# Logits of the last layer kept in HBM and transposed in the combine stage, with its product as three fp32r products of split operands

## The edit

Dispatch copies each unit's logits from PSUM to SBUF on ScalarE, right after the unit's exponentials, and SyncE stores them in HBM (512 KB a unit). TensorE waits for this copy, where it waited for the exponentials, before it takes the score buffer again. Combine loads 1024 KB a tile from HBM and puts its 16 squares of logits into place as 16 transposes, in place of 24 matmuls. Its product takes both operands as a rounded part and a rest, with three fp32r matmuls for each of 16 experts. The rounded part of a transposed quarter is written by ScalarE and the rest by VectorE, where each of them copied two quarters out of four. The experts' results are split at the stage's start (GpSimd does the second sequence's rest). The product of tile i is cut after 13 of its 16 experts, and the first two quarters of tile i+1 are transposed there. The setup's tiles are given back before combine.

```diff
@@ soft_dispatch_stage
+        logits = [mem.sb(f"logits{i}", [P, S]) for i in range(2)]
...
+                def store_logits(g):
+                    for u in range(NU):
+                        b, e = divmod(u, EG)
+                        wait(sp, logits_copied, g * NU + u + 1)
+                        sp.sem_inc(absorbed_sp, 1)
+                        dst = logits_d[b * QT:(b + 1) * QT, :, bass.ds(g * EG + e, 1), :].rearrange("i p a t -> p i (a t)")
+                        sp.dma_start(dst, logits[u % 2][:, :].rearrange("p (i t) -> p i t", t=P)).then_inc(logits_out[u % 2], 16)
...
-                        wait(pe, exp_done, it * NU + max(u - 1, 0))
+                        wait(pe, logits_copied, it * NU + max(u - 1, 0))
...
+                    def copy_logits(u):
+                        wait(act, logits_out[u % 2], 16 * (it * (NU // 2) + u // 2))
+                        nc.scalar.activation(logits[u % 2][:, :], score[u % 2][:, :], ACT.Copy).then_inc(logits_copied, 1)
...
                     exps(0)
+                    copy_logits(0)
                     for u in range(NU):
                         if u + 1 < NU:
                             exps(u + 1)
+                            copy_logits(u + 1)
                         copy_half(act, it, u, 1)
@@ soft_combine_stage
+            @block.sync
+            def _(sp):
+                for i in range(NT):
+                    wait(sp, score_done, i - 1)
+                    sp.dma_start(logits[i % 2][:, :, :], logits_d[i]).then_inc(logits_in[i % 2], 16)
...
                 def scores(i, j):
-                    pe.wait_ge(xs_ready, i * 2 + 2)
+                    pe.wait_ge(logits_in[j], (i - j) * 8 + 16)
                     wait(pe, exp_done, i)
-                    for c in range(NQ):
-                        pairs = [(xp[:, k, :], mp[:, k, c * BANK:(c + 1) * BANK])
-                                 for k in range(DK) for xp, mp in split_products((xs[j], mu_n))]
-                        for n, (xp, mp) in enumerate(pairs):
-                            last = nc.tensor.matmul(score[:, c * BANK:(c + 1) * BANK], xp, mp,
-                                                    start=(n == 0), stop=(n == len(pairs) - 1))
+                    for e in range(SE):
+                        last = nc.tensor.transpose(score[:, e * SS:(e + 1) * SS], logits[j][:, e, :], ident[:, :])
...
-                    for e in range(SE):
-                        last = nc.tensor.matmul(obank[j][:, 0:D], probsT[j][:, e, :], results[:, b, e, :],
-                                                start=(e == 0), stop=(e == SE - 1))
+                    for e in range(first, end):
+                        for n, (pp, rp) in enumerate(split_products((probsT[j], parts))):
+                            last = nc.tensor.matmul(obank[j][:, 0:D], pp[:, e, :], rp[:, b, e, :],
+                                                    start=(e == 0 and n == 0), stop=(e == SE - 1 and n == 2))
...
                 def step(i, j, b):
                     scores(i + 1, 1 - j)
-                    product(i, j, b)
-                    transposes(i + 1, 1 - j)
+                    product(i, j, b, 0, EARLY)
+                    transposes(i + 1, 1 - j, 0)
+                    product(i, j, b, EARLY, SE)
+                    transposes(i + 1, 1 - j, 1)
...
-                    if not last:
-                        take_columns(i + 1, 1 - j)
-                    if not first:
-                        finish(i - 1, 1 - j)
                     dve.wait_ge(exp_done, i + 1)
                     v.reciprocal(rinv[:, j:j + 1], rsum[:, j:j + 1]).then_inc(rinv_done, 1)
-                    for q in range(0, NQ, 2):
-                        copy_quarter(dve, i, j, q)
+                    for q in range(NQ):
+                        if q == 2 and not first:
+                            finish(i - 1, 1 - j)
+                        dve.wait_ge(quarter_rounded, i * NQ + q + 1)
+                        v.tensor_tensor(columns(1, j, q), banked(q), columns(0, j, q), ALU.subtract).then_inc(quarter_split, 1)
...
-                    for q in range(1, NQ, 2):
-                        copy_quarter(act, i, j, q)
+                    for q in range(NQ):
+                        act.wait_ge(quarter_done, i * NQ + q + 1)
+                        nc.scalar.activation(columns(0, j, q), banked(q), ACT.Copy).then_inc(quarter_rounded, 1)
+
+                for b in range(B):
+                    nc.scalar.activation(parts[0][:, b, :, :], results[:, b, :, :], ACT.Copy).then_inc(results_rounded, 1)
```

More of the change, by code:

```diff
@@ L2254, in _, with soft_dispatch_stage @@
                 transpose_rows(nc, pe, unit, bank, ident, unit_ready, transposed, split)
-def soft_dispatch_stage(nc, rows, xT, mu_n, results, ident, w1_d, b1_d, w2_d, b2_d):
+def soft_dispatch_stage(nc, rows, xT, mu_n, results, ident, w1_d, b1_d, w2_d, b2_d, logits_d):
     NU = B * EG
@@ L2288, in soft_dispatch_stage @@
         names = ("weights_in mu_ready score_done max_done exp_done rinv_done probs_done half_done item_done "
-                 "in_copied gelu_done out_copied absorbed_sp").split()
+                 "in_copied gelu_done out_copied absorbed_sp logits_copied").split()
         (weights_in, mu_ready, score_done, max_done, exp_done, rinv_done, probs_done, half_done, item_done,
-         in_copied, gelu_done, out_copied, absorbed_sp) = (mem.sem(n) for n in names)
+         in_copied, gelu_done, out_copied, absorbed_sp, logits_copied) = (mem.sem(n) for n in names)
+        logits_out = [mem.sem(f"logits_out{i}") for i in range(2)]
         half_copied = [mem.sem(f"half_copied{i}") for i in range(2)]
@@ L2308, in load @@
                                  b2_d[bass.ds(g, 1), 0, :, :].rearrange("a e n -> (a e n)").partition_broadcast(P)).then_inc(weights_in, 16)
+                def store_logits(g):
[5 more added lines that the diff above has]
+                        sp.dma_start(dst, logits[u % 2][:, :].rearrange("p (i t) -> p i t", t=P)).then_inc(logits_out[u % 2], 16)
                 load(0)
+                store_logits(0)
                 with sp.Fori(1, NEG) as g:
@@ L2316, in _ @@
                     load(g)
+                    store_logits(g)
+                for out in logits_out:
+                    sp.wait_ge(out, 16 * NEG * NU // 2)
             @block.tensor
@@ L2479, in _, with soft_combine_stage @@
                 run(act, group)
-def soft_combine_stage(nc, x_sb, xT, mu_n, results, ident):
+def soft_combine_stage(nc, x_sb, results, ident, logits_d):
     NQ = ES // BANK
@@ L2486, in soft_combine_stage @@
         mem = Memory(nc, ctx, "comb2")
-        xs = [[mem.sb(f"xs{i}{j}", [P, DK, P], F32R) for j in range(2)] for i in range(2)]
+        logits = [mem.sb(f"logits{i}", [P, SE, P]) for i in range(2)]
         probs = mem.sb("probs", [P, ES])
-        probsT = [mem.sb(f"probsT{i}", [P, SE, P]) for i in range(2)]
+        probsT = [[mem.sb(f"probsT{i}{part}", [P, SE, P], F32R) for part in range(2)] for i in range(2)]
+        parts = [mem.sb(f"parts{part}", [P, B, SE, D], F32R) for part in range(2)]
         nmax, rsum, rinv = (mem.sb(n, [P, 2]) for n in ("nmax", "rsum", "rinv"))
@@ L2493, in soft_combine_stage @@
         obank = [mem.ps(f"obank{i}", [P, BANK]) for i in range(2)]
-        names = "xs_ready score_done max_done exp_done rinv_done quarter_done out_done x_added".split()
-        xs_ready, score_done, max_done, exp_done, rinv_done, quarter_done, out_done, x_added = (mem.sem(n) for n in names)
-        quarter_copied = [mem.sem(f"quarter_copied{i}") for i in range(2)]
-        with nc.Block() as block:
+        names = "score_done max_done exp_done rinv_done quarter_done out_done x_added quarter_rounded quarter_split results_rounded".split()
+        logits_in = [mem.sem(f"logits_in{i}") for i in range(2)]
+        (score_done, max_done, exp_done, rinv_done, quarter_done, out_done, x_added, quarter_rounded, quarter_split,
+         results_rounded) = (mem.sem(n) for n in names)
+        results_split = [mem.sem(f"results_split{b}") for b in range(B)]
+        EARLY = SE - 3
+        with nc.Block() as block:
+            @block.sync
[3 more added lines that the diff above has]
+                    sp.dma_start(logits[i % 2][:, :, :], logits_d[i]).then_inc(logits_in[i % 2], 16)
             @block.tensor
@@ L2501, in scores, with transposes @@
                 def scores(i, j):
-                    pe.wait_ge(xs_ready, i * 2 + 2)
+                    pe.wait_ge(logits_in[j], (i - j) * 8 + 16)
                     wait(pe, exp_done, i)
-                    for c in range(NQ):
-                        pairs = [(xp[:, k, :], mp[:, k, c * BANK:(c + 1) * BANK])
-                                 for k in range(DK) for xp, mp in split_products((xs[j], mu_n))]
-                        for n, (xp, mp) in enumerate(pairs):
-                            last = nc.tensor.matmul(score[:, c * BANK:(c + 1) * BANK], xp, mp,
```

(82 more changed lines are left out.)

## What the kernel has to compute

```python
logits = jnp.einsum('bnd,des->bnes', x_n, mu_n)
dispatch = jax.nn.softmax(logits, axis=1)                              # over tokens
combine = jax.nn.softmax(logits.reshape(B, N, E * S), axis=-1)         # over slots
slot_in = jnp.einsum('bnd,bnes->besd', x_ln, dispatch)
h = jax.nn.gelu(jnp.einsum('besd,edh->besh', slot_in, W1) + b1[None, :, None, :], approximate=False)
slot_out = jnp.einsum('besh,ehd->besd', h, W2) + b2[None, :, None, :]
out = jnp.einsum('bsd,bns->bnd', slot_out.reshape(B, E * S, D), combine)
```

## Where the time went without the edit

| what | before |
|---|---|
| time, median of 3 (lowest to highest) | 3372.32 us (3370.8 to 3374.8) |
| the profiled execution: its own time, its span | 3370.61 us, 3368.7 us |
| mean granted clock of TensorE | 0.93 |
| TensorE, VectorE, ScalarE busy | 2852.0, 2180.7, 1595.6 us |
| dispatch, first logits to first work of combine | 2791.3 to 3110.6 us |
| combine, first work to its last addition | 3110.6 to 3360.5 us |
| a load of 1024 KB (`ffn_w_in`), issue to landing | 6.1 us |
| 2860 to 2990 us (in dispatch): TensorE busy, granted clock | 114.01 of 130 us, 0.92 |
| 3200 to 3350 us (in combine): TensorE busy, granted clock | 144.64 of 150 us, 1.00 |

### One profiled run, no edit

One profiled execution on the slowest core, in us unless ns is written; L12 is line 12 of the kernel. 1 busy time (PEld: TensorE's weight loads), 2 busy tenths in 40 slices (PEclk: granted clock), 3 DMA queues, 4 the chain that ended last, 5 costly groups with the idle time before them and its releaser, 6 DMA issues. The chain is left out here.

```text
span 3368.7 us, 49569 instructions
## 1 busy us (share of the span) xinstructions
PE 2852.0 (85%) x15984; PEld 2250.0 (67%) x15984; DVE 2180.7 (65%) x3776; ACT 1595.6 (47%) x3218; POOL 1348.0 (40%) x1262
## 2 busy tenths in 40 slices
PE   6898988998998549962599999999999828889998
PEld 5666666766766438962478888887888715555787
DVE  5666666656566337646589999999999683332232
ACT  4444444434344124422377787777777612322221
POOL 3645655556455120022056666666666520000000
PEclk9999999999999669986799999999999958898999
DMA  4000000000000133311233233333233210000000
GB/s 142 1 7 7 15 7 4 19 7 1 13 1 1 75 112 123 124 46 55 76 113 120 94 120 122 97 117 122 96 118 100 82 53 13 13 16 8 1 0 25
DMA packets 132968, 191.07 MB, mean 57 GB/s; under 512 B 11616, under 2 KB 103776, under 8 KB 129888
## 3 DMA queue, kind: packets, MB, share of 16 engines
q1 hardware_dynamic: 129632, 179.46, 16.2%
q0 software_dynamic: 3072, 8.39, 0.8%
HBM read 161.60 MB, written 26.21 MB: 56 GB/s over the span
## 5 line engine op out<-in xcount | busy, mean ns | idle before, releaser
L759 POOL TENSOR_TENSOR attn_probs<-attn_probs,attn_rinv 128x1024 f32<-128x1024 f32 (+6 forms) x256 | 356.0, 1397 | 309.9 <-DVE attn_rinv L609 300.7
L687 ACT ACTIVATE attn_probs<-attn_score,attn_nmax 128x1024 f32<-128x1024 f32 (+6 forms) x256 | 213.7, 835 | 241.1 <-DVE attn_nmax L604 234.8
L502 PE MATMUL attn_score<-attn_kT,attn_qT 128*128 128x512 f32 (+3 forms) x1248 | 308.8, 377 | 16.5 <-ACT attn_probs L687 16.1
L483 PE MATMUL attn_bank<-attn_pT,attn_V 128*128 128x512 f32 (+3 forms) x832 | 317.7, 534 | 0.9 <-ACT attn_pT L564 0.9
L751 POOL TENSOR_TENSOR attn_rs<-attn_raw,attn_in_rope 64x512 f32<-64x512 f32 x160 | 239.0, 1494 | 189.5 <-ACT attn_raw L664 183.3
L1826 ACT ACTIVATE ssm_decay<-ssm_decay,ssm_tab 128x128 f32<-128x128 f32 x1024 | 312.2, 392 | 0.0
L512 PE MATMUL attn_tbank<-main_ident,attn_probs 128*128 128x128 f32 x1376 | 204.0, 281 | 84.5 <-DVE attn_pT L562 66.9
L483 PEld LDWEIGHTS attn_bank<-attn_pT,attn_V 128*128 128x128 f32 x832 | 159.5, 196 | 151.5 <-issue 130.8
L502 PEld LDWEIGHTS attn_score<-attn_kT,attn_qT 128*128 128x128 f32 x1248 | 217.1, 190 | 54.6 <-issue 10.4
L1743 PE MATMUL ssm_ybank<-ssm_wout,ssm_yg 128*128 128x256 f32 x1024 | 244.1, 381 | 3.7 <-issue 3.6
L1698 PE MATMUL ssm_gbank<-mamba_xT,ssm_wg 128*128 128x256 f32 x1536 | 234.6, 301 | 8.5 <-DVE ssm_gate L1900 8.5
(11 more groups left out here) (280 smaller groups left out, 6156.3 us busy)
## 6 DMA issues: line engine op xcount, KB each, us to landing
ssm_decay<-sums_rows SPq DMA_DIRECT2D x128, 512.0 KB, 3.8
ssm_eacb<-decay_rows SPq DMA_DIRECT2D x224, 128.0 KB, 3.2
ffn_w_in<-moe_w_dram SPq DMA_DIRECT2D x16, 1024.0 KB, 6.1
moe_in<-disp_zeros SPq DMA_DIRECT2D x4, 1280.0 KB, 8.5
ffn_rows<-moe_in SPq DMA_DIRECT2D x8, 640.0 KB, 7.0
moe_out<-ffn_result SPq DMA_DIRECT2D x8, 640.0 KB, 6.3
values_rows<-attn_oT SPq DMA_DIRECT2D x16, 256.0 KB, 3.2
attn_V<-values_rows SPq DMA_DIRECT2D x8, 512.0 KB, 3.3
```

The costliest lines, as they stand in the source:

```text
L483: last = nc.tensor.matmul(out[:, q0:], V[b][:, j, :], pT[c][:, j, q0:], start=(j == 0), stop=(j == nb - 1))
L502: last = nc.tensor.matmul(score[u % 2][:, c0:c1], qp[:, i * P:(i + 1) * P], kp[:, c0:c1], start=(n == 0), stop=(n == 2))
L687: nc.scalar.activation(probs[u % NP][:, 0:keys_of(i)], score[u % 2][:, 0:keys_of(i)], ACT.Exp, bias=nmax[:, u % NP:u % NP + 1], scale=1.0, ...
L759: nc.gpsimd.tensor_tensor(row, row, rinv[:, u % NP:u % NP + 1].broadcast_to([P, keys_of(i)]), ALU.mult)\
```

## Expected

TensorE was taken to bound combine. Steps 43 us shorter in all and perhaps 3 us at the start give about 46 us, and dispatch gives back 10: 3372 - 46 + 10 = 3336 us, range 3319 to 3356 us.

## On the chip

Run time went down by 2.2%.

| what | after |
|---|---|
| time, median of 4 (lowest to highest) | 3296.04 us (3290.91 to 3298.29) |
| the kernel before, in the same comparison | 3371.56 us |
| ratio to the kernel before | 0.9775, 95% interval 0.9755 to 0.9796 |
| the profiled execution: its own time, its span | 3298.29 us, 3296.5 us |
| mean granted clock of TensorE | 0.925 |

The kernel is 75.5 us faster, and the two traces say where. Combine lasted 249.9 us and now lasts 173.4 us, 76.5 us less. Dispatch lasted 319.3 us and now lasts 319.1 us. The layers ahead of it, whose code is the same, ended 4.4 us later in this execution; that is not the change's.

A forecast was written before the change was run, and what follows sets the result against it.

The forecast's parts named there:

- TensorE bounds combine: In combine, TensorE is busy for 144.64 of 150 us at full clock; the chain of waits repeats every 14.88 us.
- The product gains nothing: In combine's step, 48 fp32r matmuls at 152 ns take about 7.3 us, where 32 fp32 halves took 6.92.
- The 16 that replace them: In combine, 16 transposes replace the logits' 24 matmuls and take about 2.2 us: 3.3 us less a tile.
- A step comes to 12.0 us: In combine, with smaller gaps, a step falls from 14.88 to 12.0 us; over 15 steps 43 us less.
- The new split of ScalarE and VectorE work should hide: In combine, the cut product leaves over 1 us of TensorE work between transposes sharing a bank, hiding the split.
- the first load stands against the old first logits: At combine's start, the 6.1 us load stands against a first logits stretch of the old kernel that was as long.
- perhaps 3 us more: At combine's start, the shorter logits of tile 1 save this; with the steps about 46 us together.
- 0.3 us for each of 32 units, 10 us: In dispatch, the copy delays freeing the score buffer: about 3.7 us against 3.8 us of TensorE work, costing 10 us.
- The half copy behind it on ScalarE: In dispatch, the half copy that follows the new 1.1 us logits copy on ScalarE comes late.
- The stores and loads: In dispatch, stores of 512 KB should hide behind units of 10 us; combine's starting load was put at 6.1 us.

## Afterwards

### Why the direction was right and the gain was sized too small

The kernel was forecast at 3336 us and took 3296.04 us. The main cause of the gain is the logits of combine. Before, each of 16 tiles computed them again with 24 fp32r matmuls of 512 columns, 5.47 us of TensorE work in a stage that TensorE bounds; now the stored logits are put into place by 16 transposes in about 1.8 us. A step, from one tile's product to the next one's, fell by 5.09 us: about 3.7 us by the logits, 1.2 us by the product, whose operands are now split (6.92 to 5.74 us), and 0.2 us in the transposes and waits. With the stored logits and the cut product but the old fp32 product, the kernel took 3303.05 us and a step 10.41 us where it was 14.88 us, so most of the gain is there already. With the split product and its cut but the old logits it took 3351.88 us, 18 us less than before; that kernel multiplied the second sequence by the first one's results, in as many matmuls.

Point by point:

- "TensorE bounds combine" held. In every variant TensorE's work is most of the chain of waits of combine, and sixteen more matmuls a tile made a step 1.45 us longer.
- "The product gains nothing", as the 48 fp32r matmuls that replace 32 fp32 halves of 6.92 us "are about 7.3 us": this step failed, and it is the largest error. The product takes 5.74 us, 120 ns a matmul; with 64 matmuls it took 7.76 us, 121 ns each. The forecast divided 1.82 us by 12, from the start of one run of matmuls in the state-space layer (1900.70 us) to the start of the next. The record of that run begins while TensorE was still on two fp32 matmuls of 512 columns, recorded from 1900.14 to 1901.26 us. The weight loads of the kernel before, in the same place, fit that (start us, us, engine, line, operation, idle before it):

```profile
1900.14 1.12 PE L1735 MATMUL ssm_sbank<-ssm_xw,mamba_bnat 128*128 128x512 f32 x2
...
1900.67 0.19 PEld L1698 LDWEIGHTS ssm_gbank<-mamba_xT,ssm_wg 128*128 128x128 f32 x1 [0.24 <-issue]
1901.10 1.37 PEld L1698 LDWEIGHTS ssm_gbank<-mamba_xT,ssm_wg 128*128 128x128 f32 x11 [0.24 <-issue]
1902.40 0.74 PEld L1743 LDWEIGHTS ssm_ybank<-ssm_wout,ssm_yg 128*128 128x128 f32 x4
```

  The first load stands alone, with 0.43 us to the second. The other eleven lie (1.37 - 0.19) / 10 = 118 ns apart, and from the first of them to the first load of the next run it is 1.30 / 11 = 118 ns as well. So the pace can't be read here from how far the starts of two runs lie apart; the right one stood in the trace, beside the row that was used. It is 1.56 us a step, 22 us over 14 steps.
- "The 16 that replace them", the transposes in place of the logits' matmuls, "take about 2.2 us": they take 1.75 us at pace, 109 ns each. The 1.09 us for eight in the old chain of waits reached to the point where the next logits' work took the chain over; in runs without a wait eight take 0.87 us. That was 0.4 us a step too much, about 6 us.
- "A step comes to 12.0 us": it is 9.79 us on average. Beside the two terms above, 2.25 us of transposes and gaps stood where the forecast left 2.5 us.
- "The new split of ScalarE and VectorE work should hide" was nearly right. With the fp32 product eight transposes take 0.87 us, with the split one 1.09 and 1.16 us, so 0.5 us a step is waiting that the split brought. The softmax's maximum and exponentials (2.29 and 2.16 us) end at 3198.36 us, when the shorter product's first 39 matmuls are about done (the transposes behind them start at 3198.49 us), and the fourth quarter waits 0.18 us for a subtraction (timeline of the kernel after; start us, us, engine, line, operation, idle before it):

```profile
3198.17 0.19 ACT L2638 ACTIVATION_READ_ACCUMULATOR comb_probs<-comb_score,comb_nmax 128x1 f32 x1
...
3201.15 0.42 PEld L2544 LDWEIGHTS comb_tbank<-main_ident,comb_probs 128*128 128x128 f32 x4 [0.18 <-DVE comb_probsT L2617]
```

  With a fourth product for each expert, which gives those waits work, both fell back to 0.87 us. With the product uncut, the rounding and the subtraction put 1.3 us on the chain of every step and the kernel took 3306.04 us, so the cut is worth about 10.8 us.
- At the start of combine, the first load stands against the old first logits, and the shorter logits of the second tile save "perhaps 3 us more": 23.8 us from the stage's first work to its first product became 20.3 us. The number held, but in part by luck. The load took 4.74 us and not 6.1 us, and the old first logits 8.22 us, not about as long as a load of 6.1 us. Behind the load come the first 16 transposes, which took 3.69 us, at a granted clock of 0.50 (1.2 GHz) after TensorE had waited for the load; the forecast named none of this, and 4.74 + 3.69 us came out near the old 8.22 us. The second tile's logits took 2.80 us instead of 6.67 us, 3.9 us less, and the two sets of transposes between, with the rounding and subtraction that they wait for, gave back 0.7 us.
- "0.3 us for each of 32 units, 10 us", which dispatch was to lose as the copy delays the score buffer: this step failed. The copy and store alone, with the old combine, gave a ratio of 1.000 (0.9991 to 1.001). The mechanism was read right but its budget was short. Between the end of a unit's logits and the next use of the same score buffer lie the next unit's matmuls (2.90 us) and two sets of eight transposes (0.85 us and 0.79 us, start to start), one set more than a unit's pace of about 3.8 us holds. That makes 4.5 us against a chain of 3.55 us (maximum, exponentials, copy), not 3.8 us against 3.7 us. The half copy behind it on ScalarE did come late, as forecast: it starts 0.81 us behind the end of the exponentials, where it started right behind them, and TensorE waited no longer for it.
- The stores and loads hid as forecast: 3.2 us for 512 KB and 4.8 us for 1024 KB, from issue to landing.

The sum closes to within a microsecond. Combine was forecast 46 us shorter and was 76.5 us shorter; dispatch was forecast 10 us longer and was the same. Together that is the 40 us between 3336 and 3296 us. Of the 76.5 us, 14 steps of 5.09 us less (the forecast counted 15) make 71.3 us, the start 3.5 us and the last two products with their transposes 1.7 us.

Three notes of the Trainium skill bear on these paces. Its page "TensorE: Matmul & The Clock Gate", section "LDWEIGHTS (loading the stationary operand)", puts a weight load at its columns divided by 1.2 in nanoseconds, an estimated 107 ns for 128. At full clock the transposes' pace of 109 ns agrees; at the granted clock of 0.50 the first 16 transposes of combine took 3.69 us, 231 ns each, and there the measurement decides. The same page's section "Back-to-back issue gap" has a formula for an isolated matmul that gives an estimated 109 ns for 256 columns at full clock, and says that in a stream of loads and matmuls both set the spacing; the runs here show 120 ns. The page "FP8 and Floating Point Precision", section "TensorE Precision Notes", says that true fp32 takes four passes through the array; an fp32 product of 256 columns took 6.92 / 16 = 432 ns here, near four times the estimated 109 ns, so the trace agrees. Three fp32r ones take 359 ns.

### What to carry to other kernels

Where one stage is bound by TensorE and another has slack, a result that both compute is better stored by the first and only put into place by the second: here 24 matmuls became 16 transposes, and the store cost nothing measurable. A pace must be read inside a run, from the second load to the last, and not from a run's first start when the engine still has older work; better, check it on two places with different predecessors. Before pricing a wait on a freed buffer, list everything that the waiting engine does between two uses of that buffer.

### What the runs showed of the hardware that was not expected

- Three fp32r matmuls of 256 columns, each with a weight load of its own, take 359 ns (120 ns each), less than one fp32 product of the same shape (432 ns). Over 48 or 64 of them the pace stayed at 120 to 121 ns.
- A transpose of a 128x128 fp32 square goes at 109 ns in a run, against 120 ns for an fp32r matmul with twice as many columns, so the two paces don't go by the streamed columns alone. That the weight loads set the transposes' pace fits the number; but the two differ in type as well as in columns, and no run changed the type or the loads alone, so it is not shown.
- A store of 512 KB in pieces of 512 bytes landed in 3.2 us (median of 32), and a load of 1024 KB in 4.8 us (median of 16).
